# Router scores, unchosen rows, head order and the mixing products of a two-layer transformer kernel rearranged

## The diff under test

Six things change. Score columns are spread by TensorE transposes of a broadcast column, two tiles at a time, and copied by ScalarE to the comparison buffer; the transfers out and back are gone. A row is written once, normalised twice at once by a product of two inverse roots; the chosen slots are gathered from these rows and scaled back by the ratio, which travels with the score in three bf16 pieces through the one-hot products. The passes that read and wrote all rows again are gone, as is the pass that stored x + bo: the bias is now added by GpSimd to the tile loaded. The last two head pairs are interleaved by query block, so that output products begin in step 252 or so instead of 290. The down part goes slot tile by slot tile and half by half in four bank pairs, with all its inputs kept from the gather, and layer 2's first-half hidden chunks and weights have new places. In mixing ScalarE makes the products with the current token, VectorE and GpSimd add the product with the token before, the denominator's current term is a second exponential, and its addition is GpSimd's.

```diff
+LATE = H // 2 - 2
+QK_OF = (0, 1, 0, 1, 0, 1, 0, 2)
+
+BLOCKS = [(hp, qt) for hp in range(LATE) for qt in range(NTT)] + [
+    (hp, qt) for qt in range(NTT) for hp in range(LATE, H // 2)]
+BLOCK_NO = {b: m for m, b in enumerate(BLOCKS)}
+ORDER = [(hp, qt, kt) for hp, qt in BLOCKS for kt in range(4 * qt + 4)]
+STEP_NO = {o: n for n, o in enumerate(ORDER)}
+NSTEP = len(ORDER)
...
+WO_AT = (_spread_out(_ready(0), 8, _ready(1)) + _spread_out(_ready(1), 8, _ready(2))
+         + _spread_out(_ready(2), 8, _ready(2) + 11))
...
+def spread(e, k, l, p, halves):
+
+    s = k.s
+    bank = 6 if l == 0 else (5 if p < 6 else 4)
+    e.wait_ge(s.scored, NT * l + 2 * p + 2)
+    e.wait_ge(s.wo_ev, 32 * l + halves)
+    if l == 0 and p == 7 or l == 1 and p > 0:
+        e.wait_ge(s.r_cp, 8 * l + p)
+    for i in range(2):
+        mm = e.transpose(k.P[bank][:, 128 * i:128 * i + 128],
+                         k.SC[:, 2 * p + i:2 * p + i + 1].to_broadcast([128, 128]), k.IDN)
+    mm.then_inc(s.spread, 1)
+
+
+def spread_out(e, k, l, p):
+
+    s = k.s
+    bank = 6 if l == 0 else (5 if p < 6 else 4)
+    e.wait_ge(s.spread, 8 * l + p + 1)
+    if p >= 6:
+        e.wait_ge(s.oh_mm, 28 * l + 12)
+    e.activation(k.R[:, 256 * p:256 * p + 256], k.P[bank][:, 0:256], AF.Identity).then_inc(s.r_cp, 1)
...
+    v = k.VV[:, i:i + 1]
+    k.a(e.activation(k.RP[:, i, 0:1], v, AF.Ln, bias=k.CP[:, 173:174], scale=1.0))
+    t = k.a(e.activation(k.RP[:, i, 1:2], v, AF.Ln, bias=k.CP[:, 177:178], scale=1.0 + EPS / 4))
     e.wait_ge(s.a_tick, t)
-    e.activation(r, r, AF.Exp, scale=-0.5).then_inc(s.st_r, 1)
+    e.activation(k.RP[:, i, :], k.RP[:, i, :], AF.Exp, scale=-0.5).then_inc(s.st_r, 1)
...
 def row_score(e, k, l, i):
     s = k.s
-    m, r = k.MM[:, i:i + 1], k.RR[:, i:i + 1]
+    m = k.MM[:, i:i + 1]
     e.wait_ge(s.st_r, NT * l + i + 1)
     e.wait_ge(s.v_tick, k.dot_at)
-    e.scalar_tensor_tensor(k.NM[:, i:i + 1], m, -1.0, r, ALU.mult, ALU.mult)
+    e.scalar_tensor_tensor(k.NM[:, i:i + 1], m, -1.0, k.RP[:, i, 1:2], ALU.mult, ALU.mult)
     t = k.v(e.scalar_tensor_tensor(k.T1[:, i:i + 1], m, k.NSW, k.AW[:, i:i + 1], ALU.mult, ALU.add))
     e.wait_ge(s.v_tick, t)
-    e.tensor_scalar(k.SC[:, i:i + 1], k.T1[:, i:i + 1], r, k.CP[:, 144:145] if l == 1 else 0.0,
+    e.tensor_scalar(k.SC[:, i:i + 1], k.T1[:, i:i + 1], k.RP[:, i, 0:1], k.CP[:, 144:145] if l == 1 else 0.0,
                     ALU.mult, ALU.add).then_inc(s.scored, 1)
...
+def attributes(e, k, l, lo, hi):
+
+    s = k.s
+    e.wait_ge(s.scored, NT * l + hi)
+    x, res = k.SCR[:, :, lo:hi], k.RES[:, :, lo:hi]
+    piece = k.ATT[:, lo:hi, 2:8].rearrange("p t (a q) -> p a t q", q=3)
+    t = k.v(e.reciprocal(k.SCR[:, 0, lo:hi], k.RP[:, lo:hi, 1]))
+    e.wait_ge(s.v_tick, t)
+    t = k.v(e.tensor_tensor(k.SCR[:, 0, lo:hi], k.SCR[:, 0, lo:hi], k.RP[:, lo:hi, 0], ALU.mult))
+    e.wait_ge(s.v_tick, t)
+    t = k.v(e.tensor_copy(piece[:, :, :, 0], x))
+    e.wait_ge(s.v_tick, t)
+    t = k.v(e.tensor_tensor(res, x, piece[:, :, :, 0], ALU.subtract))
+    e.wait_ge(s.v_tick, t)
+    t = k.v(e.tensor_copy(piece[:, :, :, 1], res))
+    e.wait_ge(s.v_tick, t)
+    t = k.v(e.tensor_tensor(res, res, piece[:, :, :, 1], ALU.subtract))
+    e.wait_ge(s.v_tick, t)
+    e.tensor_copy(piece[:, :, :, 2], res).then_inc(s.at_set, 1)
...
+def add_bias(e, k, i):
+    s = k.s
+    b, times = xs_no(0, i)
+    e.wait_ge(s[f"xs{b}_in"], 16 * times)
+    e.tensor_tensor(k.XS[0][b], k.XS[0][b], k.BOB, ALU.add).then_inc(s.bo_add, 1)
+
+
+def rows_gpsimd(e, k):
+    s = k.s
+
+    def tile(i):
+        row_norm_gpsimd(e, k, i)
+        e.wait_ge(s.x1_n, i + 1)
+        e.dma_start(out=k.X2B[128 * i:128 * i + 128, :], in_=k.XS[0][xs_no(0, i)[0]]).then_inc(
+            s.xb0_out if i % 2 == 0 else s.xb1_out, 16)
+        if i + 4 < NT and i > 0:
+            add_bias(e, k, i + 4)
+
+    e.wait_ge(s.bo_in, 16)
+    for i in range(5):
+        add_bias(e, k, i)
+    for i in range(12):
+        tile(i)
...
+    src = k.xd if l == 0 else k.X2
+    e.dma_start(out=k.XS[l][b], in_=src[128 * i:128 * i + 128, :]).then_inc(s[f"xs{b}_in"], 16)
 
 
 def store_rows(e, k, l, i):
     s = k.s
     b, times = xs_no(l, i)
     e.wait_ge(s.x1_n, NT * l + i + 1)
-    e.dma_start(out=k.XM[l][128 * i:128 * i + 128, :], in_=k.XS[l][b]).then_inc(s[f"xs{b}_out"], 16)
-
-
-def score_out(e, k, l, i):
-    s = k.s
-    e.wait_ge(s.scored, NT * l + i + 1)
-    e.dma_start(out=k.scr[l][128 * i:128 * i + 128].rearrange("(a b) -> a b", b=1),
-                in_=k.SC[:, i:i + 1]).then_inc(s.sc0_out if i % 2 == 0 else s.sc1_out, 16)
-
-
-def score_in(e, k, l, i):
-
-    s = k.s
-    e.wait_ge(s.sc0_out if i % 2 == 0 else s.sc1_out, 16 * (8 * l + i // 2 + 1))
-    e.dma_start(out=k.R[:, 128 * i:128 * i + 128],
-                in_=k.scr[l][128 * i:128 * i + 128].rearrange("(a b) -> a b", a=1).to_broadcast([128, 128])
-                ).then_inc(s.r0_in if i % 2 == 0 else s.r1_in, 16)
+    e.dma_start(out=k.XO[l][128 * i:128 * i + 128, :], in_=k.XS[l][b]).then_inc(s[f"xs{b}_out"], 16)
...
 def attn_sync(e, k):
     s = k.s
-    for i in range(NT):
-        if i >= 2:
-            e.wait_ge(s.p0_out if i % 2 == 0 else s.p1_out, 16 * (i // 2))
-        e.dma_start(out=k.PR[i % 2], in_=k.xd[128 * i:128 * i + 128, :]).then_inc(
-            s.p0_in if i % 2 == 0 else s.p1_in, 16)
-        if i >= 1:
-            bias_out(e, k, i - 1)
-    bias_out(e, k, NT - 1)
-    e.wait_ge(s.p0_out, 16 * NT // 2)
-    e.wait_ge(s.p1_out, 16 * NT // 2)
     e.wait_ge(s.g_mm, len(GROUPS))
     for i in range(5):
         load_rows(e, k, 0, i)
     for i in range(NT):
-        score_out(e, k, 0, i)
-        if i == NT - 1:
+        store_rows(e, k, 0, i)
+        if i >= 1 and i + 4 < NT:
+            load_rows(e, k, 0, i + 4)
+        if i == 11:
             turn_rows(e, k, 0, 0)
-        store_rows(e, k, 0, i)
-        score_in(e, k, 0, i)
-        if 1 <= i and i + 4 < NT:
-            load_rows(e, k, 0, i + 4)
-
-
-def bias_out(e, k, i):
-    e.wait_ge(k.s.bo_add, i + 1)
-    e.dma_start(out=k.X0[128 * i:128 * i + 128, :], in_=k.PR[i % 2]).then_inc(
-        k.s.p0_out if i % 2 == 0 else k.s.p1_out, 16)
-
-
-def plain_variance(e, k, l):
-
-    s = k.s
-    t = k.v(e.tensor_tensor(k.FT, k.VV, k.RR, ALU.mult))
-    e.wait_ge(s.v_tick, t)
-    e.tensor_tensor(k.FT, k.FT, k.RR, ALU.mult).then_inc(s.f_v, 1)
+    turn_rows(e, k, 0, 1)
...
+def scale_slots(e, k, l, b):
+
+    s = k.s
+    e.wait_ge(s.at_v, 2 * l + b + 1)
+    for q in range(4):
+        j = 4 * b + q
+        e.wait_ge(s[f"xe{j}_in"], 16 * (l + 1))
+        if q >= 2:
+            e.wait_ge(s[f"xt{q - 2}_in"], 16 * (2 * l + b + 1))
+        elif b == 1:
+            e.wait_ge(s[f"xt{q + 2}_in"], 16 * (2 * l + 1))
+        e.tensor_scalar(k.XGB[l][q % 2], k.XE[l][j], k.RS[:, 0, j:j + 1], 0.0, ALU.mult, ALU.add).then_inc(s.xg_s, 1)
...
+    for j in range(8):
         for h in range(2):
+            bias(j, h)
             for hc in range(FC):
+                if j == 0 and h == 0 and hc % 4 == 0:
+                    e.wait_ge(s[f"w{hc // 4}_in"], 16 * (2 * l + 2))
                 down(j, hc, h)
...
+    def normed(j):
+        x = k.XE[l][j]
+        e.wait_ge(s.y_r, 8 * l + j + 1)
+        e.tensor_scalar(x, x, k.MM[:, j:j + 1], k.RP[:, j, 0:1], ALU.subtract, ALU.mult).then_inc(s.yn, 1)
+
+    for j in range(8):
+        add(j)
+        if j > 0:
+            moments(j - 1)
+        if j > 1:
+            normed(j - 2)
+    moments(7)
+    normed(6)
+    normed(7)
...
-def ffn_sync(e, k, l):
-    s = k.s
-    stored(e, k, l, 15)
-    dst = k.X2 if l == 0 else k.out
-
-    def plain_in(t):
-        if t >= 2:
-            e.wait_ge(s.xd0_out if t % 2 == 0 else s.xd1_out, 16 * (8 * l + t // 2))
-        e.dma_start(out=k.XD[t % 2], in_=k.XM[l][128 * t:128 * t + 128, 0:D]).then_inc(
-            s.xd0_in if t % 2 == 0 else s.xd1_in, 16)
-
-    def plain_out(t):
-        e.wait_ge(s.xd_f, NT * l + t + 1)
-        if l == 0:
-            e.wait_ge(s.xd_n, t + 1)
-            e.dma_start(out=k.X2B[128 * t:128 * t + 128, :], in_=k.XDB[t % 2]).then_inc(
-                s.xb0_out if t % 2 == 0 else s.xb1_out, 16)
-        e.dma_start(out=dst[128 * t:128 * t + 128, :], in_=k.XD[t % 2]).then_inc(
-            s.xd0_out if t % 2 == 0 else s.xd1_out, 16)
-
-    plain_in(0)
-    for t in range(NT):
-        if t + 1 < NT:
-            plain_in(t + 1)
-        plain_out(t)
-        if t == 7:
-            turn_rows(e, k, l, 1)
...
+def half_unit(i):
+
+    return 16 * (i // 4 + 1) + 3 + 3 * (i % 4)
+
+
+def tiles_at(hu, lag):
+    return [i for i in range(12) if half_unit(i) + lag == hu]
...
     def lerp(i):
         blk, c = i // NC, i % NC
-        dd, xl = k.DD[i % 2], k.XL[blk % 2]
+        xl, lp = k.XL[blk % 2], k.LP[i % 2 if i < NC else 0]
         prev, cols = k.XTM[:, c, 15:527], slice(c * 512, c * 512 + 512)
-        if c % 4 == 0:
-            e.wait_ge(s.xtb0_in if c < 4 else s.xtb1_in, 64 * (blk + 1))
```

(195 more changed lines are left out.)

983 lines of the change are left out of this document (493 added, 490 removed), and 4 rows, old and new, of the table SEMAPHORES.

## The program it belongs to

```python
x = ln(x + attention(x))             # 16 causal heads of 64, a slope per head, + bo
x = ln(x + routed_ffn(x))            # the top half of the tokens by x @ w_router:
                                     #   x[i] += sigmoid(score) * ffn(x[i]); the others pass
xx = shift(x, 1)                     # the token before
k, v, r = (mix_a * x + (1 - mix_a) * xx) @ W_a.T    # a = k, v, r
x = ln(x + (sigmoid(r) * wkv(decay, first, k, v)) @ Wo.T)
w = x @ w_r + b_r
x = ln(where(w > threshold(top half), ffn(x), x))
# ln(x) = (x - mean(x)) / sqrt(var(x) + 1e-5)
# ffn: 1024 -> 4096 -> gelu -> 1024
```

## The kernel as it stood

| what | us |
|---|---|
| time, median of 3 runs | 2256.73 |
| lowest and highest of the 3 | 2243.83, 2263.84 |
| span of the profiled execution, slowest core | 2142.4 |
| spans of the 8 cores | 2133.8 to 2142.4 |
| PE, DVE, ACT, POOL busy in the span | 1266.1, 751.9, 712.9, 350.4 |

### Profiler output for the unedited kernel

The page is one execution under the profiler, slowest core; times in us unless marked ns, Lnnn a source line. Parts: engine busy times, 40 slices in busy tenths (PEclk is TensorE's granted clock), DMA queues, the critical chain, the costliest instruction groups (busy, mean ns, idle before and its releaser), DMA issues.

```text
span 2142.4 us, 20461 instructions; the slowest of 8 cores (2133.8 to 2142.4 us)
## 1 busy us (share of the span) xinstructions
PE 1266.1 (59%) x5872; PEld 496.4 (23%) x5872; DVE 751.9 (35%) x1498; ACT 712.9 (33%) x1164; POOL 350.4 (16%) x319
## 2 busy tenths in 40 slices
PE   4999989884343112836596467647443203737596
PEld 1333323221111001413242023212121101313242
DVE  1444443343232130210111699968552221100111
ACT  2788877773110000312021044433330111213021
POOL 3111111001001010001021465534110010000010
PEclk9999999997666555968798588878776656869798
DMA  9222251033457667379346310021508178579221
GB/s 174 72 80 69 70 105 54 1 89 43 63 44 96 65 63 91 90 206 213 104 109 139 72 40 20 23 51 42 77 28 114 37 76 87 123 115 214 80 79 40
DMA packets 90435, 179.79 MB, mean 84 GB/s; under 512 B 44501, under 2 KB 53205, under 8 KB 85336
## 3 DMA queue, kind: packets, MB, share of 16 engines
q0 software_dynamic: 20160, 77.63, 23.2%
q1 hardware_dynamic: 70168, 100.85, 21.6%
HBM read 172.08 MB, written 56.71 MB: 107 GB/s over the span
## 4 chain that ended last, share of the span: by engine, by line
DMA 45%; PE 30%; DVE 10%; SPq 6%; issue 6%; ACT 3%; DVEq 0%; POOL 0%; another core or an unknown queue 0%; ACTq 0%; POOLq 0%
DMA scr<-STATS 21%; DMA y<-XD 6%; DMA X<-XD 6%; PE CX L1011 5%; PE P L1011 5%; PE CX L366 5%; DMA X<-XS 4%; PE P L326 4%; PE SL L995 3%; PE SL L342 3%; SPq L916 3%; PE P L319 2%; DMA XS<-X 2%; DVE AB L1358 2%; DVE CXS L759 1%
## 5 line engine op out<-in xcount | busy, mean ns | idle before, releaser
L995 PE MATMUL SL<-XTA,W 128*128 128x512 bf16 x512 | 119.5, 390 | 159.2 <-DMA XTA<-XG 159.2
L995 PE MATMUL SL<-XTB,W 128*128 128x512 bf16 x512 | 114.5, 388 | 88.9 <-DMA XTB<-XG 88.9
L326 PE MATMUL P<-XB,WQK 128*128 128x512 bf16 x512 | 148.5, 390 | 27.1 <-DMA XB<-xT 27.1
L1050 ACT ACTIVATE H<-SL,CP 128x512 bf16<-128x512 f32 x128 | 87.9, 687 | 228.7 <-PE SL L995 228.7
L500 ACT ACTIVATE PB<-SL,BSP 128x512 bf16<-128x512 f32 (+1 forms) x240 | 133.1, 619 | 57.0 <-PE SL L342 55.7
L503 ACT ACTIVATE PB<-SL 128x1024 bf16<-128x1024 f32 x140 | 138.6, 1013 | 28.0 <-PE SL L342 26.2
L436 PE MATMUL P<-CB,G 128*128 128x1 bf16 x240 | 10.6, 165 | 229.9 <-DVE G L632 229.9
L533 ACT ACTIVATE STATS<-STATS,CP 128x1 f32<-128x1 f32 x32 | 9.4, 294 | 377.7 <-DVE STATS L599 377.5
L342 PE MATMUL SL<-QK 64*128 64x512 bf16 (+3 forms) x640 | 116.7, 361 | 12.6 <-ACT PB L503 9.0
L1077 DVE TENSOR_SCALAR XD<-XD,STATS 128x1024 f32<-128x1024 f32 x32 | 24.0, 753 | 280.3 <-DMA XD<-X 280.3
L622 DVE TENSOR_SCALAR_CACHE_REDUCE JV<-R,STATS 128x128 bf16<-128x128 f32 x32 | 11.1, 346 | 312.4 <-DMA R<-scr 211.2
(11 more groups left out here) (190 smaller groups left out, 2192.0 us busy)
## 6 DMA issues: line engine op xcount, KB each, us to landing
X<-XS SPq DMA_DIRECT2D x32, 514.0 KB, 18.5
W<-W1g POOLq DMA_DIRECT2D x16, 1024.0 KB, 30.6
XS<-X SPq DMA_DIRECT2D x32, 512.0 KB, 9.6
XD<-X SPq DMA_DIRECT2D x32, 512.0 KB, 4.5
W<-W2g POOLq DMA_DIRECT2D x12, 1024.0 KB, 15.8
PR<-x SPq DMA_DIRECT2D x16, 512.0 KB, 4.1
X<-PR SPq DMA_DIRECT2D x16, 512.0 KB, 4.1
X<-XD SPq DMA_DIRECT2D x16, 512.0 KB, 5.5
```

Of the source, the lines that this page charges most:

```text
L326: mm = e.matmul(out, k.WQK[:, w0:w0 + 128], k.XB[c][:, b * 512:b * 512 + 512], start=(c == 0), stop=(c == NC - 1))
L995: mm = e.matmul(P[i % 4], w[:, q + c * 128:q + c * 128 + 128], k.XTS[l][b][:, c * 512:c * 512 + 512], start=(c == 0), stop=(c == NC - 1))
L1050: e.activation(k.HB[b][:, hc * 512:hc * 512 + 512], P[i % 4], act, bias=k.CP[:, b1 + hc:b1 + hc + 1], scale=1.0).then_inc(s.h_done, 1)
```

## Measured

The kernel now needs 24.6% less time.

| | us |
|---|---|
| time after, median of 4 (lowest, highest) | 1699.6 (1695.58, 1793.29) |
| time before, median of 4, one of them from the same timing | 2250.28 |
| ratio after to before, 95% interval | 0.7543 (0.7494 to 0.7591) |
| time and span of the profiled execution after | 1699.43, 1697.9 |
| span of the profiled execution before | 2142.4 |

The change made the kernel faster, by 551 us in the times and by 444.5 us in the spans. After, time and span differ by 1.5 us. The highest time after is a disturbed run, which the ratio leaves out. The old kernel's times here lie 108 us above its profiled span; in two later timings, on two chips, it took 2154.97 and 2165.87 us at the median, with the span of its slowest core within 2 us of each time.

What follows compares the result with a forecast made beforehand. The prediction took the kernel to be bound by a chain through DMA around the router, not by an engine. Its terms, 366 + 90 + 64 + 15 = 535 us, came off 2257 us to give 1722 us, range 1620 to 1830.

Steps and rivals of the forecast that it cites:

- Waits behind the router: Around the router, TensorE's waits for comparisons, turned slots and bias: 556 us, of which 190 us stay and 366 us go.
- Row sums: In the output products, TensorE's 110.8 us wait for row sums loses 90 us, as more tiles run beside attention.
- two VectorE operations of about 1 us in 32 units: In mixing, VectorE loses one subtraction and hands one addition to GpSimd in each unit: 64 us off.
- An earlier start of the down part's last evictions and scatters: At the end of the down part, its last evictions and scatters start earlier: 15 us off.
- The way to the other side: GpSimd's queue and memory traffic hold up row tiles, mixing waits on ScalarE: 2290 us; slower by over 1%, chance 0.02.
- the 16.4 us that a column needs to land: Per row tile, a score column going out takes 16.4 us at the median, 32 times; row stores and loads queue behind.

## Looking back

### Why the prediction was right, and where its parts were not

The main cause of the result is that the router's scores no longer go through memory. With the 32 column writes of 0.5 KB and the 32 reads behind them put back, and the transposes left out, the changed kernel took 2024.48 us instead of 1699.6, 325 us more. The second cause is the pass that read and wrote all rows again: with this alone put back, as traffic and waits, the kernel took 1803.65 us, 104 more. With both put back it took 2133.33 us, and the old kernel on the same chip 2154.97 us. The writes alone, with nothing reading them and no engine waiting for them, cost 127 of the 325 us.

**The forecast, 1722 us, and its range, 1620 to 1830, held.** The time was 1699.6 us. But the sum of 535 us was taken off a time of 2257 us, while its rows came from an execution with a span of 2142.4 us. Between spans the gain was 444.5 us, so the sum was some 90 us too large; between times it was 551 us, because the old kernel's median there lay 108 us above the span of its profile. These two differences, of 114 us between time and span and of 90 us in the sum, nearly cancelled: that the forecast came within 23 us of the time is luck in part.

**Waits behind the router: 556 us before, 190 us to stay, 366 us off.** The prediction summed TensorE's waits for comparisons, turned slots and bias. Right in direction and size. The old rows were comparisons 229.9, turned slots 159.2 and 88.9, and the bias 78.4 us. After, TensorE waits 33.4 us for comparisons, 71.2 for the scores that it spreads, 33.8 and 39.9 for turned slots and 4.7 for down weights: 183 us, so that 373 us went. The reason given, that transfers and passes go from the chain, is what the two put-backs confirm.

**Row sums: 90 of 110.8 us off "as more of these tiles run beside attention".** The wait went, to 5.1 us for that row, but the reason fails. With the head pairs taken one after the other again the time rose by 16 us only, and the wait to 16.1 us. With the heads interleaved and the score transfers put back, TensorE waited 340.4 us for comparisons and 46.8 us for row sums, 387 us; in the old kernel it was 229.9, 110.8 and 7.9 us, 349 us. So the wait for sums belongs to the main cause: with the transfers back it is there again, part of it as a wait for comparisons.

**Mixing: two VectorE operations of about 1 us in 32 units, 64 us off.** This is the main step that failed. The mixing stage shrank by 114 us, from 601 to 487; with the scores through memory again, and VectorE's operations still gone, it lasted 591 us. So the new split among the engines brought some 10 us beside the old transfers. Without them, one subtraction put back in each unit cost 16 us in the time for 33 us of VectorE's busy time; for two operations that makes an estimate of 32 us, half of the term. Summing busy time priced VectorE as if nothing else ended last; in the changed kernel it waits 69.5 us for ScalarE's products.

**An earlier start of the down part's last evictions and scatters: 15 us.** Not so. From the last down product to the first product of mixing TensorE waited 37.6 us before and waits 65.6 us after, 28 us more. The row before, and the longest wait in it, stands against the 65.6 us of the row L1392 after:

```profile
PE SL L1294 <- DVE XL L1346: 45.7, 9, 37.6
```

The chain points to the reason: the last scatter of rows on it, 3.37 us at the end of the old kernel's down part, takes

```profile
892.61 36.34 DMA X<-XE,IDS
```

while 6 MB of mixing weights are under way from GpSimd's queue and the DMA share between 884 and 950 us is 0.97. These three loads are issued at 873.4 to 874.5 us, 18 us before the scatter; in the old kernel they were issued at 1005.6, 1111.0 and 1111.5 us, at least 56 us before its last scatter at 1167.6. The scatter took 33 to 37 us in all six kernels with one thing or two put back as well. No run took the loads away or moved them, so the collision is read from the traces and not shown.

**The way to the other side, GpSimd's queue holding each row tile up.** It did not come about: in the changed kernel its casting stores land in 6.1 us. It does with the columns written beside them: then they land in 17.7 us, and the chain of waits runs through GpSimd's store and the next load, for three tiles in a row at 34 to 36 us each.

**What the prediction did not see** is a part of how the transfers cost. It took the 16.4 us that a column needs to land as time for which the next work, and the row stores and loads behind it in the queue, must wait. Writing the same columns with nothing reading them and no engine waiting cost 127 us: the row stores landed in 13.3 us instead of 3.4, and GpSimd's casting stores, in a queue of their own, in 17.7 instead of 6.1. The Trainium skill, "DMA: Bandwidth & Descriptors", section "Specifications", gives 512 B as the smallest transfer at line rate and says that below it the DMA does a read-modify-write; a column is 128 pieces of 4 bytes. The trace agrees that such writes are dear (17.5 us for 0.5 KB), but no run here shows the mechanism.

### What to carry to other kernels

A transfer of 0.5 KB in pieces of 4 bytes can cost more than one of 512 KB, and not only to the engine that waits for it: look at what else lands late beside it, and replace it by a transpose where TensorE is idle anyway. That the small pieces are the reason is not shown, as no run wrote the same 0.5 KB in one piece. Count waits of one engine by what releases them and remove the shared cause once; terms for busy time saved elsewhere count only where that engine ends last. Take the time and the rows of a forecast from the same execution, or check that time and span agree.

### What the runs showed of the hardware

- Thirty-two column writes of 128 pieces of 4 bytes, waited for by no engine, raised the median landing of the first layer's 512 KB row stores from 3.4 to 13.3 us, and of its row loads from 5.1 to 11.6 us; the second layer's loads went from 3.6 to 4.4 us only.
- This reached transfers that another engine issued: GpSimd's casting stores went from 6.1 to 17.7 us while SyncE issued the columns, and the 20224 packets of GpSimd's queue took 28.3% of the 16 DMA engines' span of 1824.5 us instead of 24.9% of 1697.9 us. The Trainium skill, "DMA: Bandwidth & Descriptors", section "Issuing engines are not separate DMA queues", says that transfers of all engines run on the same 16 DMA engines and interleave; the trace agrees.
- The old kernel's median time was 2250.28 us over the four runs that the result was set against, and 2154.97 and 2165.87 us in two later timings on two chips. The changed kernel was timed once, so whether it varies as much stays open, and with it the share of the 551 us that another occasion would show.
- The same VectorE operation on 128 by 512 took 1438 ns on average in mixing with one more VectorE operation ahead of it, and 1104 ns without it; its partner on GpSimd runs at the same time, but what lengthens it was not tested.
